# A four-layer graph network on one core: radial weight chunks taken one by one, with other places between the stages

## The edit

Chunks are made one by one in their natural order, and the product with `w4lo` runs on all 128 rows of the same activation tile, so that it also takes in the low activation. The low halves of block 1 are subtracted on VectorE right behind those of block 0, before the mask, and not after the attention probabilities. Chunks change places: 7 instead of 8 behind the projection, 6 singly instead of 2 pairs in the MLP, 1 instead of 4 ahead of the layer 1 lift and 4 instead of 2 behind it. The two other groups of 4 and 2 keep their size. VectorE copies chunk 24 in place of 23. SyncE waits until the radial features have landed before it issues `wqk` and all that follows.

```diff
-T_SOFT, T_PROBT, T_ATTN, T_PROJ, T_NORM2, T_MLP, T_DOWN, T_NORM3, T_LIFT = 2, 4, 6, 8, 16, 18, 22, 26, 30
-DOWN_AT = (6, 10)
+T_SOFT, T_PROBT, T_ATTN, T_PROJ, T_NORM2, T_MLP, T_DOWN, T_NORM3, T_LIFT = 2, 4, 6, 8, 15, 17, 23, 27, 28
+DOWN_AT = (4, 6, 8, 10, 12, 14)
...
-ORDER = [8 * s + 4 * h + j for s in range(4) for j in range(4) for h in range(2)]
-POS = [ORDER.index(c) for c in range(EC)]
...
-        by_dve = (23, 27, 30)
+        by_dve = (24, 27, 30)
...
             sp.dma_start(cols[:, :], cols_d).then_inc(in_cols, 16)
+            sp.wait_ge(in_feat, 16)
             sp.dma_start(wqk[:, :, :], wqk_d).then_inc(in_wqk, 16)
...
-                        act.wait_ge(tpw_mm, paired(p))
-                        act.activation(tpw[:, ORDER[p], :], P[BANK[p]][:, :], ACT.Copy,
+                        act.wait_ge(tpw_mm, p + 1)
+                        act.activation(tpw[:, p, :], P[BANK[p]][:, :], ACT.Copy,
...
                 if j in DOWN_AT:
-                    i = T_MLP + 2 * DOWN_AT.index(j)
-                    tpw_out(range(i, i + 2))
+                    i = T_MLP + DOWN_AT.index(j)
+                    tpw_out(range(i, i + 1))
...
             low_half(0)
+            low_half(1)
 
             dve.wait_ge(counts_mm, 1)
...
-            low_half(1)
             dve.wait_ge(o_mm, 1)
...
-                for p in ps[::2]:
-                    s, j = p // 8, ORDER[p] % 4
+                for p in ps:
+                    s, half, col = p // SBC, p % SBC // 4, p % 4 * 128
...
-                    low, high = stk[s][:, 0, j * 128:j * 128 + 128], stk[s][:, 1, j * 128:j * 128 + 128]
-                    pe.matmul(P[BANK[p]][:, :], low, w4hi[:, :], start=True, stop=False)
-                    pe.matmul(P[BANK[p + 1]][:, :], high, w4hi[:, :], start=True, stop=False)
-                    pe.matmul(P[BANK[p]][:, :], low[0:64, :], w4lo[0:64, :], start=False, stop=True).then_inc(tpw_mm, 1)
-                    pe.matmul(P[BANK[p + 1]][:, :], high[64:128, :], w4lo[64:128, :], start=False,
-                              stop=True).then_inc(tpw_mm, 1)
+                    if BANK[p] in BANK[:p]:
+                        pe.wait_ge(*taken(max(k for k in range(p) if BANK[k] == BANK[p])))
+                    if p >= T_DOWN and BANK[p] == 4:
+                        pe.wait_ge(res_ready, 2)
+                    h = stk[s][:, half, col:col + 128]
+                    pe.matmul(P[BANK[p]][:, :], h, w4hi[:, :], start=True, stop=False)
+                    pe.matmul(P[BANK[p]][:, :], h, w4lo[:, :], start=False, stop=True).then_inc(tpw_mm, 1)
...
                 if f in DOWN_AT:
-                    i = T_MLP + 2 * DOWN_AT.index(f)
-                    paths(range(i, i + 2))
+                    i = T_MLP + DOWN_AT.index(f)
+                    paths(range(i, i + 1))
```

More of the change, by code:

```diff
@@ L258, in taken @@
             return (tpw_dve, n) if p in by_dve else (tpw_act, p + 1 - n)
-        def paired(p):
-            return p // 2 * 2 + 2
         def path_views(p):
-            return (tpw[:, ORDER[p], :].rearrange("p (q u) -> p q u", q=4),
+            return (tpw[:, p, :].rearrange("p (q u) -> p q u", q=4),
                     P[BANK[p]][:, :].rearrange("p (q u) -> p q u", q=4))
@@ L381, in _ @@
             for p in y0_by_pool:
-                c = ORDER[p]
                 pool.wait_ge(*taken(p))
-                pool.tensor_scalar(tpw[:, c, 128:384], tpw[:, c, 128:384], cols[:, C_Y + 4 * c:C_Y + 4 * c + 1], None,
+                pool.tensor_scalar(tpw[:, p, 128:384], tpw[:, p, 128:384], cols[:, C_Y + 4 * p:C_Y + 4 * p + 1], None,
                                    ALU.mult).then_inc(y0_pool, 1)
@@ L604, in tpw_out @@
                         continue
-                    dve.wait_ge(tpw_mm, paired(p))
+                    dve.wait_ge(tpw_mm, p + 1)
                     w, q = path_views(p)
-                    dve.tensor_scalar(w[:, 1:3, :], q[:, 1:3, :], y0s[:, ORDER[p]:ORDER[p] + 1], None, ALU.mult)
+                    dve.tensor_scalar(w[:, 1:3, :], q[:, 1:3, :], y0s[:, p:p + 1], None, ALU.mult)
                     dve.tensor_scalar(w[:, 0:4:3, :], q[:, 0:4:3, :], PATH_SCALE, None, ALU.mult).then_inc(tpw_dve, 1)
             def times_y0(p):
-                c = ORDER[p]
                 dve.wait_ge(*taken(p))
-                dve.tensor_scalar(tpw[:, c, 128:384], tpw[:, c, 128:384], cols[:, C_Y + 4 * c:C_Y + 4 * c + 1], None,
+                dve.tensor_scalar(tpw[:, p, 128:384], tpw[:, p, 128:384], cols[:, C_Y + 4 * p:C_Y + 4 * p + 1], None,
                                   ALU.mult).then_inc(y0_in, 1)
@@ L874, in paths @@
                         pe.wait_ge(split_ready, 2)
-                    if p == 8:
+                    if p == SBC:
                         pe.wait_ge(split_ready, 4)
                         pe.wait_ge(split_pool, 4)
[L878 to L882, removed]
-                    low, high = stk[s][:, 0, j * 128:j * 128 + 128], stk[s][:, 1, j * 128:j * 128 + 128]
-                    pe.matmul(P[BANK[p]][:, :], low, w4hi[:, :], start=True, stop=False)
-                    pe.matmul(P[BANK[p + 1]][:, :], high, w4hi[:, :], start=True, stop=False)
-                    pe.matmul(P[BANK[p]][:, :], low[0:64, :], w4lo[0:64, :], start=False, stop=True).then_inc(tpw_mm, 1)
-                    pe.matmul(P[BANK[p + 1]][:, :], high[64:128, :], w4lo[64:128, :], start=False,
-                              stop=True).then_inc(tpw_mm, 1)
+                    if BANK[p] in BANK[:p]:
[5 more added lines that the diff above has]
+                    pe.matmul(P[BANK[p]][:, :], h, w4lo[:, :], start=False, stop=True).then_inc(tpw_mm, 1)
             def keep_clock(n):
```

## The computation

```python
def _L0(x, edge_index, ...):          # 128 x 512, 8 heads
    q, k, v = split(layer_norm(x, ln1_w, ln1_b) @ w_in.T + b_in)
    attn = softmax(q @ k.T / 8 + add_mask)        # mask from the 4096 edges
    x = x + (attn @ v) @ w_out.T + b_out
    return x + relu(layer_norm(x, ln2_w, ln2_b) @ w1.T + b1) @ w2.T + b2
def _L1(node_feats, edge_attrs, edge_feats, ...):
    x0, x1 = lin_irreps(node_feats, W_up0, W_up1)
    h = edge_feats                                # 4096 x 8
    for W in (W_mlp1, W_mlp2, W_mlp3):            # hidden 64
        h = SILU_2MOM * silu(h @ W / sqrt(W.shape[0]))
    tpw = h @ W_mlp4 / sqrt(64)                   # 4096 x 512: the path weights
    w1, w2, w3, w4 = split(tpw, 4)
    p1 = w1 * x0[sender] * y0                     # p2, p3, p4 likewise
    return lin_irreps(segment_sum(p1 .. p4, receiver), W_out0, W_out1) / 10
```

## The kernel as it stood

| | us |
|---|---|
| median of 3 runs | 175.55 (175.53 to 175.77) |
| profiled execution, its own time | 176.04 |
| its span in the trace | 174.2 |
| TensorE busy | 163.6 (94%) |
| VectorE busy | 131.0 (75%) |
| ScalarE busy | 121.2 (70%) |
| GpSimd busy | 95.8 (55%) |

### One profiled run, no edit

One profiled execution on the slowest core, in us unless ns is written; L12 is line 12 of the kernel. 1 busy time (PEld: TensorE's weight loads), 2 busy tenths in 40 slices (PEclk: granted clock), 3 DMA queues, 4 the chain that ended last, 5 costly groups with the idle time before them and its releaser, 6 DMA issues.

```text
span 174.2 us, 2954 instructions
## 1 busy us (share of the span) xinstructions
PE 163.6 (94%) x937; PEld 120.0 (69%) x939; DVE 131.0 (75%) x386; ACT 121.2 (70%) x316; POOL 95.8 (55%) x104
## 2 busy tenths in 40 slices
PE   7899999979999999999699999999999989799993
PEld 2246994534599899965467777777777756689861
DVE  1699939995259786685899999898989917796441
ACT  2287974943898888637798999999999920277200
POOL 2197074330899999029176877767767650560010
PEclk9999999999999999999999999999999999999999
DMA  6999999994406000000000000896000000000001
GB/s 142 415 401 423 419 418 356 413 421 145 169 4 241 4 0 0 4 2 0 0 2 0 0 0 4 256 448 261 0 4 2 0 0 0 0 4 0 0 0 60
DMA packets 4108, 21.85 MB, mean 125 GB/s; under 512 B 717, under 2 KB 1485, under 8 KB 2174
## 3 DMA queue, kind: packets, MB, share of 16 engines
q1 hardware_dynamic: 3822, 21.26, 31.6%
q10 hardware_dynamic: 272, 0.42, 0.7%
HBM read 21.42 MB, written 0.26 MB: 124 GB/s over the span
## 4 chain that ended last, share of the span: by engine, by line
PE 81%; DVE 11%; ACT 4%; issue 2%; POOL 1%; DVEq 0%
PE bank L1042 11%; PE bank L1000 9%; PE bank L1052 4%; PE bank L919 4%; PE bank L1049 4%; PE bank L865 4%; PE bank L1033 4%; PE bank L1044 4%; PE bank L1034 4%; PE bank L982 4%; PE bank L983 3%; PE bank L984 3%; PE bank L903 3%; PE bank L1101 3%; PE bank L966 2%
## 5 line engine op out<-in xcount | busy, mean ns | idle before, releaser
L390 POOL TENSOR_TENSOR ac_lo<-prod,ac_hi 128x512 fp32r<-128x512 f32 x32 | 41.0, 1282 | 18.4 <-ACT ac_hi L517 18.4
L511 ACT ACTIVATE ysel<-oh,cols 128x128 f32<-128x128 f32 x96 | 31.3, 394 | 0.0
L1042 PE MATMUL bank<-ysel,prod 128*128 128x384 f32 x64 | 25.9, 486 | 0.9 <-DVE prod L770 0.9
L330 POOL TENSOR_TENSOR rstd<-ve,neghalf 128x1 f32<-128x1 f32 x6 | 4.0, 663 | 37.8 <-DVE ve L581 37.8
L372 POOL TENSOR_SCALAR gsel<-src_i,iota_p 128x128 fp32r<-128x128 int32 x32 | 23.8, 765 | 0.0
L420 ACT ACTIVATE tpw<-bank 128x512 f32<-128x512 f32 x29 | 15.7, 598 | 10.4 <-PE bank L887 10.1
L517 ACT ACTIVATE ac_hi<-prod 128x512 fp32r<-128x512 f32 x32 | 19.9, 622 | 1.0 <-DVE prod L767 1.0
L1044 PEld LDWEIGHTS bank<-oh,prod 128*128 128x128 f32 x64 | 12.1, 189 | 8.5
L767 DVE TENSOR_TENSOR prod<-bank,tpw 128x384 f32<-128x384 f32 x32 | 17.4, 544 | 0.0
L1000 PE MATMUL bank<-hT,w 128*128 128x128 f32 x128 | 16.9, 277 | 0.0
L1000 PEld LDWEIGHTS bank<-hT,w 128*128 128x128 f32 x128 | 15.5, 191 | 0.8 <-issue 0.5
(11 more groups left out here) (176 smaller groups left out, 403.2 us busy)
## 6 DMA issues: line engine op xcount, KB each, us to landing
w<-in_w SPq DMA_DIRECT2D x8, 1024.0 KB, 17.0
l2w<-in_l2w SPq DMA_DIRECT2D x2, 2048.0 KB, 10.1
wqk<-in_wqk SPq DMA_DIRECT2D x1, 2048.0 KB, 9.9
src_i<-in_srow SPq DMA_DIRECT2D x2, 1024.0 KB, 8.6
wv<-in_wv SPq DMA_DIRECT2D x1, 1024.0 KB, 12.1
wout<-in_wout SPq DMA_DIRECT2D x1, 1024.0 KB, 15.5
brow<-in_brow SPq DMA_DIRECT2D x1, 768.0 KB, 13.5
feat_wm<-in_feat ACTq DMA_DIRECT2D x1, 280.0 KB, 4.7
```

The costliest lines, as they stand in the source:

```text
L390: pool.tensor_tensor(ac_lo[b][:, :], prod[b][:, 1:5, :].rearrange("p q u -> p (q u)"), ac_hi[b][:, :], ALU.subtract).then_inc(ac_left, 1)
L511: last = act.activation(ysel[k][:, m, :], one, ACT.Copy, scale=y_of(c, m + 1))
L1042: pe.matmul(P[7][:, 0:384], p[:, 0, :], ysel[k][:, :, :].rearrange("p m n -> p (m n)"), start=first, stop=last, skip_group_check=True)
```

## Timing with the edit

Faster: a run takes 1.8% less time than it did.

The changed kernel takes 172.49 us (172.34 to 172.84), against 175.66 us (175.53 to 176.02) for the kernel before beside it: a ratio of 0.9815, 95% interval 0.9801 to 0.983, so 3.2 us faster. The forecast was 172.4.

What follows compares the result with a forecast made beforehand. TensorE, in order, was taken to bound almost all of the span. Gains of 1.1 + 1.2 - 0.45 + 1.2 + 0.1 = 3.15 gave 172.4 us, 8 times in 10 between 171.4 and 173.7.

Steps and rivals of the forecast that it cites:

- Attention: Before the projection: block 1's two subtractions move into VectorE's idle 2.19, mask charged 0.5; projection starts about 1.1 us earlier.
- Behind the projection: Transposes of zn, held by eight chunks: seven single chunks at 0.47 take 3.3 against 4.5, 1.2 us gained.
- MLP: TensorE is full there: two pairs cost 2.35, six single chunks 2.8, so 0.45 us lost.
- Ahead of the lift: Layer 1: lift starts near 79.0, not 80.44; four chunks (1.9) then precede the gathers, which gain 1.2 us.
- Start: Kernel start: gains at most 0.2, as warm-up products hold TensorE until 6.4; 0.1 us in the sum.
- The way in which it could have ended slower: All-row w4lo product takes 0.43, and subtractions take 3.5, holding the softmax more than they free: about 176.5 us; slower 0.04.

## Review

### Why the prediction was right, and where its terms were off

The forecast was 172.4 us, 3.15 less than the 175.55 known then; the changed kernel took 172.49, against 175.66 beside it. The main cause of the 3.2 us is the new form of the chunks of path weights: each is made, waited for and copied alone, its low-weight product on all 128 rows. With only the whole-array product put into the kernel before, it gained 1.0 us (ratio 0.9944, 0.9928 to 0.996). With chunks put back into pairs in the old places it took 174.25 us, where single chunks in the same places took 173.14 (ratios 0.9917 and 0.984). The earlier subtractions on VectorE add about 0.7 us (173.43 us with them put back, ratio 0.9854 against 0.9815), the new places of the chunks about 0.4 (0.984 against 0.9815), the later weight transfers nothing (0.9817). The intervals of these three ratios overlap that of the changed kernel (0.9801 to 0.983); that the subtractions and the places count rests on the stretches of the traces. That leaves about 2.1 us for the new form, which fits the two steps measured, 1.0 and 1.1 to 1.4; no run has the new form alone, and 0.31 of the second step lies in the attention, in a kernel that already has the earlier subtractions.

That the total fits within 0.1 us is partly luck: against the forecast the terms below were off by -0.3, +0.1, -0.2, +0.4 and 0.0, which cancel. Term by term, as lead gained:

- **Attention, forecast 1.1, measured 0.8.** Ahead of the projection TensorE had waited 1.19 us for VectorE's two subtractions of the low halves of block 1; they now stand in an idle stretch before the mask, and that wait is gone. I charged 0.5 us of delay to the mask for GpSimd working beside them; the softmax came 1.2 us later (27.45, not 26.27), and TensorE waits 0.95 for the probabilities ahead of their first transposes. Each subtraction took 1.65 us there and 0.69 with GpSimd's subtractions held back, a kernel that took 172.0 us. The term was mis-sized although the same subtraction's 1.80 us beside GpSimd in the kernel before was known and used for the other side of the sum. The Trainium skill ("SBUF — State Buffer", section "Who interferes with whom") says that a VectorE instruction with two SBUF inputs contends with a GpSimd instruction that reads SBUF, and that the contention is an exclusive lock. By that rule VectorE's two subtractions and GpSimd's two alternate, and the trace agrees: VectorE's first ends 0.55 us after GpSimd's first (24.52, 23.97), GpSimd's second 1.13 after that (25.65), VectorE's second 0.56 after that (26.21).
- **Behind the projection, forecast 1.2, measured 1.31, but for a partly wrong reason.** I read the late transposes of zn as the sum of the products: eight chunks in pairs, 4.5 us, against seven at 0.47. The whole-array product alone shortened this stretch by 0.18 us, the single chunks by 0.70 (7.78 in pairs, 7.08 single), the seventh instead of the eighth chunk by 0.34. What held TensorE was the wait for ScalarE's copies, which could start only when a whole pair was done. The kernel before showed this as a gap of 0.48 us in the weight loading ahead of a pair, ended by ScalarE's copies, and with the whole-array product alone TensorE's own wait there grew from 0.20 to 0.36 us: the third pair started 5.89 us after the projection as before, and what the first two pairs had gained was lost. The step that failed is taking a stretch as the sum of its products without asking who frees the banks.
- **MLP, forecast a loss of 0.45, measured 0.62.** The six single chunks cost what was forecast (0.46 each). The two pairs had cost 2.2, not 2.35: the forecast put the step behind a pair 0.2 longer, and it is 0.1 longer (its eight products take 0.91 until the next operation, against 0.82 behind a single chunk).
- **Ahead of the lift, forecast 1.2 for lift and gathers together, measured 1.58.** Here the direction held, and so did the mechanism for the lift: with one chunk and not four ahead of it the lift starts 1.25 us after the transposes, not 2.87; with four chunks back ahead of it 2.33. The size was off because I took over the time at which the lift's input had been copied before (78.9, 1.3 after the transposes), while ScalarE had been late there with copies of chunks; after the change it is copied 1.1 after them. The other part is that the gathers start 2.83 after the lift, not the 3.06 of the forecast (1.16 and 1.9): 1.16 was the lift's busy time, while the next product follows its start after 0.89, and the four chunks take 1.94. They hide almost wholly behind work that the gathers need anyway: the lifted features are written at 80.02 and the gathers start at 80.14, right behind the last chunk's product (79.91, at the usual 0.23); with two chunks there TensorE waited 0.71 for the features and the gathers came 2.68 after the lift.
- **Start, forecast 0.1, measured 0.07.** That is inside the start's scatter of 0.3 and more. With the weights issued at once again the time is the same (ratio 0.9817).

The way in which it could have ended slower had two conditions. One was that the low-weight product on all rows keeps the 0.43 us of the 64-row one. It takes 0.23, like the whole-array products beside it: the 0.33 ahead of the 64-row products and the 0.43 until the next operation belong to the change of shape, since weights are not loaded under the product before them at either change (the weight loading idles 0.36 and 0.24). The Trainium skill ("TensorEngine Tiling (Array Packing)", section "Key Properties") says that changing the tiling mode drains TensorE; by that rule a pair has two such drains, and the trace agrees, with its two gaps of 0.36 and 0.24. A gap of 0.24 also stands ahead of the weight loads of whole-array f32 products in the projection, so it is no sign of a drain by itself; what ties both to the change of shape is that a pair took 0.93 us, not 0.99, when only the rows of its low-weight products were changed. The other condition, that VectorE's two subtractions take 3.5 us beside GpSimd, nearly held (3.34), but they held the softmax by 1.2 us and freed 2.0 between softmax and projection.

### What to carry to other kernels

A half-array product that saves a quarter of the array work can cost more than it saves when it stands between whole-array products: here four whole products took 0.93 us, and two whole plus two concurrent half ones 0.99 and 0.1 more in the step behind them. Where matmul results are drained by another engine through a few banks, signal and wait for each bank by itself; pairing cost 1.1 to 1.4 us here without adding an instruction. Move filler work from ahead of a serial step to behind it as far as the step after that waits for another engine anyway; in a stretch where TensorE is full it is paid in full (here 0.8 us, against the 1.4 that the moves gained in two other places).

### What the runs showed of the hardware that was not expected

- A VectorE instruction on 128x4 elements that reads one SBUF tile (`smax` scaled) took 0.79 us beside a subtraction on GpSimd, and 0.17 without it; the mask (128x128, one SBUF input) 0.85 beside it, 0.23 without it. So the delay is not limited to long instructions or to two SBUF inputs, and the short one took more than four times as long. An instruction that reads one bank and one SBUF tile was spared: `prob` (128x512) took 0.69 beside GpSimd's subtraction in the changed kernel, as without one.
- Issuing `wqk` and all that follows it 3.3 us later changed nothing: `wqk` took 8.2 us from issue to landing, not 9.9, and was there before its use.
